# First projections as one loop over tiles, and the delta-rule blocks in two halves of eight heads

### What does this kernel compute?

```python
q, k, v = heads(x @ Wq), l2norm(heads(x @ Wk)), heads(x @ Wv)
beta = 2.0 * sigmoid(x @ Wb)
q, k = rope(q), rope(k)
# per chunk of 64 rows, along the sequence, with a state S per head
A = tril(einsum('bhik,bhjk->bhij', K, K) * bt, -1)
rhs = V - einsum('bhck,bhkv->bhcv', K, S)
Vn = solve_triangular(eye + A, rhs, lower=True)
S = S + einsum('bhck,bhcv->bhkv', K * bt[..., None], Vn)
...
k = k * beta[..., None]
attn = softmax(causal(einsum('bqhd,bkhd->bhqk', q, k) * scale))
out = einsum('bhqk,bkhd->bqhd', attn, v_new) @ Wo
...
x = layernorm(x + out)     # then an FFN, a second attention, a mixture of experts
```

### Which lines change?

The projections become one loop per engine over tiles: in the turn of tile c, TensorE also transposes the queries of tile c-7 and the keys of tile c-8, and DVE and ACT copy these out in the same turn; the group's rotation steps are spread over the turns of the next group. The queries and keys have counters of their own. `x` is loaded in four parts of four tiles, the identity first. In the last group DVE instead of POOL does the key half of the sine products and the key rows.

In `delta_blocks` a unit is two tiles of 8 heads instead of one tile of 16: 8 units for heads 0 to 7, then 8 for heads 8 to 15. Each half has its own stores, loads, inversion and inverse loads; scratch layouts and packet lengths follow (runs of 8 x 16 floats, where there were 16 x 16). The core of the diff:

```diff
 # phase_qkv: sync
+            def load_x(q):
+                for b in range(B):
+                    sp.dma_start(g.X[R * b:R * b + R, G4 * q:G4 * q + G4, :], x_d[b, P * q:P * q + P].rearrange("(c i) d -> i c d", i=R)).then_inc(ld_x[q], 16)
+            sp.dma_start(g.idf[:, :], g.ident_d).then_inc(ld_i, 16)
+            load_x(0)
+            load_x(1)
             sp.dma_start(cosT[:, :, :], g.cos_d).then_inc(ld_c, 16)
             sp.dma_start(sinT[:, :, :], g.sin_d).then_inc(ld_c, 16)
+            load_x(2)
+            load_x(3)
...
 # scalar
+            transposed(0)
+            for c in range(NT + KLAG):
+                q, j = c // G4, c % G4
+                if c + 1 < NT:
+                    transposed(c + 1)
+                if c < NT:
+                    rows(c)
+                if j == 0 and 0 < q <= NG:
+                    exp(q - 1)
+                if j == 3 and 0 < q <= NG:
+                    k_rows(q - 1)
+                if c >= KLAG:
+                    k_operands(c - KLAG)
+                if j == 0 and 0 < q <= NG:
+                    root(q - 1)
...
 # vector (cosines_and_sums, beta_steps, keys and queries are the steps of the old group(q))
+            for c in range(NT + QLAG):
+                q, j = c // G4, c % G4
+                if c < NT:
+                    evac(c)
+                if QLAG <= c and (c < NT or j):
+                    q_operands(c - QLAG)
+                if 0 < q <= NG:
+                    if j == 0:
+                        cosines_and_sums(q - 1)
+                    if j == 1:
+                        beta_steps(q - 1)
+                        keys(q - 1)
+                        if q == NG:
+                            key_rows(dve, nc.vector, LAST)
+                    if j == 2:
+                        queries(q - 1)
+                if QLAG <= c and c >= NT and not j:
+                    q_operands(c - QLAG)
...
 # tensor
             xpose(0)
-            for c in range(NT):
+            for c in range(NT + KLAG):
                 if c + 1 < NT:
                     xpose(c + 1)
-                project(c)
-                if c % G4 == G4 - 1 and c >= G4:
-                    for j in range(G4):
-                        operands((c // G4 - 1) * G4 + j)
-            for j in range(G4):
-                operands((NG - 1) * G4 + j)
+                if c < NT:
+                    project(c)
+                if QLAG <= c < NT + QLAG:
+                    q_heads(c - QLAG)
+                if KLAG <= c:
+                    k_heads(c - KLAG)
...
 # delta_blocks: vector
+            for x in range(2):
+                dve.wait_ge(l_ok[x], 16 * 2 * B)
...
+                for j in range(CH - 1):
+                    n_m, n_i = j + 1, CH - 1 - j
+                    t = bcast(tmp[:, :], [[H2 * n_i, n_m], [n_i, H2], [1, n_i]])
+                    a = bcast(L[:, x, j, :, j + 1:], [[0, n_m], [CH, H2], [1, n_i]])
...
 # scalar
+            for u in range(NP):
+                act.wait_ge(uw_ps, u + 1)
+                uw_rows(nc.scalar.copy, u).then_inc(uw_ok[1], 1)
+                if u in (1, 3):
+                    load_inverse(act, u // 2 + 2, 1)
+            for n in (4, 5, 6):
                 load_inverse(act, n, 1)
...
 # sync
+            for y in range(4):
+                x, o = y // 2, y % 2 * NT // 2
                 for i in range(2):
+                    sp.wait_ge(at_ok[i], 8 * (y + 1))
+                sp.dma_start(g.gram_d[x, :, :, o * P:(o + NT // 2) * P], AT[:, x, :, o:o + NT // 2, :].rearrange("p f c n -> p f (c n)")).then_inc(gram_st[y], 16)
+                if y == 1:
                     load_blocks(sp, 0, 0)
+                    load_blocks(sp, 0, 1)
             load_blocks(sp, 1, 0)
...
+            for x in range(2):
+                sp.wait_ge(t_step, STEPS * (x + 1))
+                sp.dma_start(g.inv_d[x], T[:, x, :, :, :].rearrange("p m h i -> p (m h i)")).then_inc(inv_st, 16)
+                for n in range(NT4 * x, NT4 * x + NT4):
+                    load_inverse(sp, n, 0)
```

More of the change, by code:

```diff
@@ L108, in _ @@
                 sp.wait_ge(kk_sb, 2 * G4 * (q + 1))
-                for j in range(4 if q < NG - 1 else 2):
+                for j in range(4 if q < LAST else 2):
                     store_heads(sp, q, 1, SLOT * j + HD, HD)
@@ L137, in operands, with exp @@
                 nc.scalar.copy(QKT[q % 2][:, 4:8, :, o:o + R], ps[:, 6, :].rearrange("p (x b i) -> p x b i", x=4, b=B)).then_inc(kk_sb, 1)
-            for q in range(NG + 1):
-                for j in range(G4):
[L141 to L148, removed]
-                    for j in range(G4):
[L150 to L157, removed]
+            def exp(q):
+                be = g.beta[:, q * G4:(q + 1) * G4, :]
+                act.wait_ge(v_sb, (q + 1) * G4)
+                nc.scalar.activation(be, be, ACT.Exp, scale=-1.0).then_inc(bexp, 1)
@@ new lines, in root, with k_rows @@
+            def root(q):
+                act.wait_ge(ss_ok, q + 1)
+                act.wait_ge(pad_ok, 3)
+                nc.scalar.activation(ss[:, :, :], ss[:, :, :], ACT.Sqrt, bias=g.eps[:, 1:2]).then_inc(rs_ok, 1)
+            def k_rows(q):
+                act.wait_ge(kn_ok, q + 1)
+                nc.scalar.copy(g.VK[:, q * G4:(q + 1) * G4, :, HD:2 * HD], g.KBP[:, q * G4:(q + 1) * G4, :, 0:HD]).then_inc(kr_ok, 1)
+            transposed(0)
[13 more added lines that the diff above has]
+                    root(q - 1)
@@ L158, in _, with rope_views, sines @@
             act.wait_ge(kk_sb, 2 * G4 * NG)
             for j in (2, 3):
-                store_heads(act, NG - 1, 1, SLOT * j + HD, HD)
+                store_heads(act, LAST, 1, SLOT * j + HD, HD)
+        def rope_views(q):
+            rs = slice(q % 2 * G4, q % 2 * G4 + G4)
+            return qk[:, rs, :].rearrange("p c (h e) -> p c h e", e=HD), t2[:, :, :].rearrange("p c (h e) -> p c h e", e=HD)
+        def sines(engine, q, h):
+            qv, t2v = rope_views(q)
+            for lo, hi in ((0, 8), (8, 0)):
+                sv = bcast(sinT[:, q * G4:(q + 1) * G4, lo:lo + 8], [[HD, G4], [0, H], [1, 8]])
+                engine.tensor_tensor(t2v[:, :, h:h + H, lo:lo + 8], qv[:, :, h:h + H, hi:hi + 8], sv, ALU.mult).then_inc(sin_ok, 1)
@@ new lines, in key_rows @@
+        def key_rows(eng, engine, q):
+            gs = slice(q * G4, (q + 1) * G4)
+            eng.wait_ge(rs_ok, 2 * q + 2)
+            eng.wait_ge(rot_ok, 2 * q + 1)
+            kv = qk[:, q % 2 * G4:q % 2 * G4 + G4, D:].rearrange("p c (h e) -> p c h e", e=HD)
+            engine.tensor_tensor(g.KBP[:, gs, :, 0:HD], kv, bcast(ss[:, :, :], [[H, G4], [1, H], [0, HD]]), ALU.mult).then_inc(kn_ok, 1)
+            eng.wait_ge(kn_ok, q + 1)
+            eng.wait_ge(beta_ok, 2 * q + 2)
+            engine.tensor_tensor(g.KBP[:, gs, :, HD:2 * HD], g.KBP[:, gs, :, 0:HD], bcast(g.beta[:, gs, :], [[H, G4], [1, H], [0, HD]]), ALU.mult).then_inc(kb_ok, 1)
@@ L172, in evac, with q_operands, cosines_and_sums @@
                 nc.vector.tensor_copy(g.beta[:, c, :], ps[:, 4 + c % 2, D:D + H]).then_inc(v_sb, 1)
[L174 to L180, removed]
+            def q_operands(c):
+                q, o = c // G4, c % G4 * R
+                dve.wait_ge(qT_ps, c + 1)
+                if q >= 2 and c % G4 == 0:
+                    dve.wait_ge(g.q_st[q % 2], 16 * (q // 2))
+                nc.vector.tensor_copy(QKT[q % 2][:, 0:4, :, o:o + R], ps[:, 7, :].rearrange("p (x b i) -> p x b i", x=4, b=B)).then_inc(qt_sb, 1)
+            def cosines_and_sums(q):
                 dve.wait_ge(qk_sb, (q + 1) * G4)
                 if q == 0:
-                    dve.wait_ge(ld_c, 48)
+                    dve.wait_ge(ld_c, 32)
                 else:
                     dve.wait_ge(rot_ok, 2 * q)
[L186 to L191, removed]
+                cv = bcast(cosT[:, q * G4:(q + 1) * G4, :], [[HD, G4], [0, 2 * H], [1, HD]])
+                nc.vector.tensor_tensor(t1[:, :, :].rearrange("p c (h e) -> p c h e", e=HD), rope_views(q)[0], cv, ALU.mult).then_inc(cos_ok, 1)
                 dve.wait_ge(sq_ok, q + 1)
@@ L200, in group, with queries @@
                 nc.vector.reciprocal(ss[:, :, :], ss[:, :, :]).then_inc(rs_ok, 1)
+            def queries(q):
                 dve.wait_ge(pad_ok, 3)
                 if q:
[L203 to L221, removed]
+                    dve.wait_ge(qT_ps, q * G4)
+                nc.vector.tensor_tensor(qp[:, :, :, HD:2 * HD], t1[:, :, 0:D].rearrange("p c (h e) -> p c h e", e=HD),
+                                        t2[:, :, 0:D].rearrange("p c (h e) -> p c h e", e=HD), ALU.add).then_inc(rot_ok, 1)
@@ L223, in _ @@
         @block.gpsimd
         def _(pool):
-            def group(q):
-                gs = slice(q * G4, (q + 1) * G4)
+            pool.wait_ge(ld_c, 32)
+            for q in range(NG):
                 rs = slice(q % 2 * G4, q % 2 * G4 + G4)
-                qv = qk[:, rs, :].rearrange("p c (h e) -> p c h e", e=HD)
```

(133 more changed lines are left out.)

187 lines of the change are left out of this document (78 added, 109 removed).

### What does the profiler show before the change?

How to read it: one execution, slowest core, us unless ns; L and a number is a source line. 1 busy time by engine, 2 the same in 40 slices (tenths; PEclk the granted TensorE clock), 3 DMA queues, 4 the chain that set the end, 5 groups by cost and what they waited for, 6 DMA issues and landing times. The chain is left out here.

```text
span 1201.3 us, 25481 instructions
## 1 busy us (share of the span) xinstructions
PE 955.7 (80%) x10099; PEld 580.7 (48%) x10099; DVE 617.3 (51%) x2049; ACT 460.6 (38%) x1057; POOL 200.0 (17%) x374
## 2 busy tenths in 40 slices
PE   4675830366653999998999889878999998989997
PEld 2443730355442555554897345433555554854443
DVE  1544437322222777773543535510777772837665
ACT  1443520021111466664322775553366665540000
POOL 0545102110000233332000300000133332300000
PEclk9888555665555899999987999979799999989999
DMA  4043350311223033201000000000000000200000
GB/s 107 12 88 63 94 160 15 129 48 39 78 50 69 1 79 124 48 1 57 24 1 19 5 1 1 1 1 1 1 2 1 1 2 1 72 1 14 18 18 22
DMA packets 44654, 44.16 MB, mean 37 GB/s; under 512 B 9628, under 2 KB 38520, under 8 KB 43896
## 3 DMA queue, kind: packets, MB, share of 16 engines
q1 hardware_dynamic: 38952, 36.23, 11.6%
q10 hardware_dynamic: 5104, 4.74, 1.8%
q0 software_dynamic: 480, 1.57, 0.4%
HBM read 23.51 MB, written 14.81 MB: 32 GB/s over the span
## 5 line engine op out<-in xcount | busy, mean ns | idle before, releaser
L739 DVE CUSTOM_DVE_ANT_0 l_masked_scores<-psum,mask_q_rows 128x384 bf16<-128x384 f32 (+3 forms) x512 | 225.4, 488 | 74.5 <-PE psum L686 73.0
L761 ACT ACTIVATE l_probs<-psum 128x512 f32<-128x512 f32 (+1 forms) x384 | 181.4, 524 | 158.0 <-PE psum L672 156.3
L774 POOL TENSOR_SCALAR_AFFINE_SELECT l_probs<-l_probs 128x256 f32<-128x256 f32 x256 | 101.0, 407 | 424.3 <-ACT l_probs L761 424.0
L686 PE MATMUL psum<-kb_heads,q_heads 32*128 32x384 f32 (+3 forms) x512 | 112.9, 501 | 15.9 <-DVE l_neg_max_rows L728 14.3
L2006 PE MATMUL psum<-expert_w,rows_32k 128*128 128x512 f32 x256 | 116.7, 609 | 1.4 <-PEq L44 1.4
L686 PE MATMUL psum<-l_k_heads,l_q_heads 32*128 32x384 f32 (+3 forms) x512 | 114.0, 506 | 4.2 <-DVE l_neg_max_rows L728 2.7
L672 PE MATMUL psum<-l_q_and_max,l_k_heads 32*128 32x256 f32 (+3 forms) x512 | 111.9, 474 | 3.1 <-DVE l_q_and_max L745 2.9
L672 PE MATMUL psum<-l_q_and_max,kb_heads 32*128 32x256 f32 (+3 forms) x512 | 111.1, 468 | 3.0 <-DVE l_q_and_max L745 2.8
L704 PE MATMUL psum<-l_probs,rows_32k 128*32 128x512 f32 (+3 forms) x1024 | 95.9, 452 | 2.6 <-POOL l_probs L774 2.6
L672 PEld LDWEIGHTS psum<-l_q_and_max,l_k_heads 32*128 32x128 f32 x512 | 57.4, 188 | 58.5 <-ACT l_probs L761 32.9
L672 PEld LDWEIGHTS psum<-l_q_and_max,kb_heads 32*128 32x128 f32 x512 | 56.3, 185 | 58.8 <-ACT l_probs L761 33.1
(11 more groups left out here) (313 smaller groups left out, 1583.1 us busy)
## 6 DMA issues: line engine op xcount, KB each, us to landing
gram_scratch<-rows_32k SPq DMA_DIRECT2D x4, 1024.0 KB, 6.8
rows_32k<-v_new SPq DMA_DIRECT2D x128, 32.0 KB
x_rows<-in_L_attn_x_dram SPq DMA_DIRECT2D x4, 512.0 KB
heads_scratch<-rows_32k SPq DMA_DIRECT2D x2, 1024.0 KB, 5.4
heads_scratch<-q_kb_T SPq DMA_DIRECT2D x2, 1024.0 KB, 5.5
inverse_scratch<-block_inv SPq DMA_DIRECT2D x1, 2048.0 KB, 6.3
q_heads<-heads_scratch SPq DMA_DIRECT2D x2, 1024.0 KB, 6.9
ent_w<-in_L_ffn_ent_w_dram SPq DMA_DIRECT2D x2, 1024.0 KB
```

The costliest lines, as they stand in the source:

```text
L686: mm = nc.tensor.matmul(ps[:, row_bank(G, u, i), o:o + w], QT(b, gq)[r, t * P:(t + 1) * P], KT(b, gq)[r, 0:w], start=True, stop=True)
L739: last = nc.vector.tensor_tensor_reduce(out=junk[:, ROW_AT[G, u] % 2, i, o:o + w], in0=ps[:, row_bank(G, u, i), o:o + w], in1=g.maskq[:, N ...
L761: nc.scalar.activation(PT[:, G % 2, 2 * (u % 2) + i, o:o + w], ps[:, e_bank(G, u, i), 0:w], ACT.Exp, scale=SCALE).then_inc(x_ok, 1)
L774: last = nc.gpsimd.affine_select(out=d, in_=d, pattern=[[0, 2], [1, P]], compare_op=ALU.is_ge, fill=0.0, base=0, channel_multiplier=-1)
```

### How fast was the old version?

| what | us |
|---|---|
| time before, median of 3 (lowest, highest) | 1211.26 (1208.12, 1224.02) |
| the profiled execution, own time | 1202.99 |
| its span in the trace | 1201.3 |
| PE, DVE, ACT, POOL busy in the span | 955.7, 617.3, 460.6, 200.0 |

### Faster or slower?

New time over old: 0.9615, so faster.

The changed kernel takes 1158.7 us (median of 4 executions, 1155.37 to 1163.93) where the kernel before takes 1211.19 us (1208.12 to 1224.02): ratio 0.9615, interval 0.956 to 0.9669. Its profiled execution took 1160.36 us, with a span of 1158.6 us.

The account below looks back on a forecast made before the run. Up to the scan no engine is full: engines taking turns and two DRAM round trips bound the kernel. Terms 5 + 28 + 12 = 45 us off 1211 gave 1166 us, range 1148 to 1184 us.

Parts of the forecast that it names:

- an earlier start: At TensorE's wait for all of x: a quarter of x and the weights should do, starting 5 us earlier.
- the projections: Before the scan: groups two to four save 20 us in all, the work behind the last tile 8 us more.
- the delta blocks: Blocks and inverses through DRAM: processing in two halves overlaps trips and products with other work; net 12 us saved.
- A group of four tiles: In the projections: with operands lagging, the rotation runs under the projections; 16 to 18 us per group instead of 24.43.
- The stall forecast for the root and the sums: In each projection group: the root and the key sums may cost a stall of 1 to 2 us.
- The tail: Behind the last tile: loses part of GpSimd's chain and the operands of the group before; 8 us saved.
- a first round trip: In the delta blocks: the first DRAM trip starts some 15 us earlier, under the second half's Gram copies.
- The inversions: In the delta blocks: twice as many instructions for the inverses, estimated to cost 6 us more.
- the last 12 us trip stays: At the end of the delta blocks: the last trip, 12 us, remains on the path.
- the overlap of the first half's products with the second inversion: In the delta blocks: half of the products run under the second inversion; no size of its own given.
- The rival: Projections: mixed in-order queues keep groups at 22 us or more; with overlap lost too, 1196 us; no separate chance given.
- short packets: In the delta blocks: twice as many, shorter packets eat the overlap; part of the 1196 us case, no separate chance.

Follow-up runs that it names:

- the halves alone: Kernel before with only its delta_blocks replaced by the changed version, two halves of eight heads, and its projections kept; 1173.5 us, ratio 0.9711.

### Why was the prediction right on the time and wrong on two of its terms?

The forecast was 1166 us, the result 1158.7 us. The forecast took 45 us off the path to the scan (5 for an earlier start, 28 for the projections, 12 for the delta blocks), and the scan starts 52.6 us earlier: 6.4 for the start, 18.7 for the projections, 27.5 for the delta blocks. The projections were priced 9 us too high and the delta blocks 15 us too low; that the time came out within 8 us owes something to luck, since these errors point opposite ways.

Main cause of the outcome: two independent gains on the one chain that leads to the scan. With the new projections alone the scan started 26.4 us earlier and the kernel took 0.9777 of the time; with the halves alone 29.9 us earlier and 0.9711; both together 52.6 us earlier and 0.9615. That the two add up holds within the 3.5 us by which profiles of the same code differ.

- The start, forecast 5 us earlier, came 6.4 us earlier: TensorE's first transposition moved from 15.90 to 9.50 us.
- A group of four tiles, forecast at 16 to 18 us instead of 24.43 us, has a period of 16.73 us. From the first transposition to the last tile's q and k rows in SBUF it is 21.2 us less, where 20 was forecast. The reason given holds: TensorE had stood for the rotation, and now transposes older operands and projects the next tiles meanwhile. Its busy time in a group's period went from 18.11 of 24.43 us to 15.39 of 16.73 us, at granted clocks of 0.86 and 1.00. So 5.0 of the 7.7 us are idle time that went, and 2.7 us are about the same work at a higher clock, which the forecast did not name. The stall forecast for the root and the sums is there too, 1.23 us of TensorE waiting for ScalarE's copy.
- The tail, from the last tile's rows to the last copy of its group's query operands, was the failed step: "loses part of GpSimd's chain and the operands of the group before: 8 us more". It lost nothing, 27.2 us where it was 26.8, and to the last copy of the key operands, behind which the Gram products start, it grew from 28.6 to 31.4 us, which is where 2.1 us more went. The query transposes of tiles 9 to 11 and the key transposes of 8 to 11, which the lags of 7 and 8 tiles leave over, are still in it; how much they cost no run shows. GpSimd's chain was in part not lost but moved: DVE does the last group's key work and comes to its queries later. Given back to GpSimd, that work alone shortened the tail by 2.5 us at a like granted clock. And DVE's key sums now wait 1.78 us for GpSimd's square, which took 3.94 us beside DVE's cosines; the kernel before had no such wait in its tail. Across the tail TensorE is idle for up to 7 us at a time and its granted clock is 0.62.
- The delta blocks, which go through DRAM and back twice, were mis-sized: "Net 12 us", a net that was not added up from its parts, and 27.5 us came. What was forecast as a first round trip that starts "some 15 us earlier" made the wait of 21.18 us vanish altogether: with the first half's loads held back until all Gram blocks were stored, 14.9 us of wait came back, so 14.9 us were overlap, and 6.3 us are left to the smaller trip. The inversions cost 6.0 us more, as estimated. The stretch from the inversion to the scan, which the forecast left nearly as it was ("the last 12 us trip stays"), fell from 31.9 to 21.9 us: with the inverses held back until both halves were done it took 40.8 us, so that the overlap of the first half's products with the second inversion is worth 18.9 us. Without it the halves were 8.9 us slower there than the kernel before: 4.8 us because the same 512 products ran at a mean granted clock of 0.71 instead of 0.93, and 4.0 us of longer waits for loads. The forecast had seen this overlap and gave it too little.
- The rival, in-order queues of VectorE and ScalarE that hold TensorE so that a group still takes 22 us or more, did not come about: 16.73 us. Nor did short packets eat the overlap in the delta blocks: 27.5 us came.
- Behind the scan the two profiles differ by 9.9 us the wrong way. 8.4 us of them lie in the first attention, at a granted clock of 0.94 where it was 1.00, and they are not in the medians: less the scan's start they are 961.5 us before and 961.6 us after. A loss of a few us there is not excluded.

### What carries over to other kernels?

Where a serial stage goes through DRAM and back, halving the work lets one half's trip lie under the other half's compute; price it as the whole wait that the trip causes, less the finer instructions, and look at both ends of the stage, since the products behind it overlap too. A software pipeline with a lag moves its last tiles into the tail: work moved to the engine that the tail waits for can lengthen it, even if that engine is faster at it (here by 2.5 us in one pair of profiles, though a product of the key rows takes DVE 1.22 us and GpSimd 1.93 us). When two profiles differ in a stage that the diff does not touch, look at the granted clock and at the medians before making it a cost of the change.

### What did the runs show of the hardware that was not expected?

DVE's products of two SBUF tensors take longer when GpSimd works at the same time. In the projections of the kernel before, the groups by form show (after the bar: busy us, mean ns, then idle):

```profile
L189 DVE TENSOR_TENSOR rope_t<-rows_32k,rope_cos 128x2048 f32<-128x2048 f32 x3 | 6.8, 2283 | 0.0
...
L204 DVE TENSOR_TENSOR q_slot_rows<-rope_t 128x1024 f32<-128x1024 f32 x2 | 2.3, 1160 | 0.0
```

and in the changed kernel:

```profile
L231 DVE TENSOR_TENSOR rope_t<-rows_32k,rope_cos 128x2048 f32<-128x2048 f32 x3 | 8.9, 2961 | 0.0
L259 DVE TENSOR_TENSOR q_slot_rows<-rope_t 128x1024 f32<-128x1024 f32 x2 | 4.5, 2226 | 0.0
```

The same product of 128x1024 goes from 1160 to 2226 ns, the one of 128x2048 from 2283 to 2961 ns. The timeline of both engines in the changed kernel shows how:

```profile
53.01 1.93 POOL L201 TENSOR_TENSOR kb_slot_rows<-rows_32k,k_sumsq 128x1024 f32<-128x1024 f32 x1 [1.80 <-DVE k_sumsq L253]
...
53.80 2.23 DVE L259 TENSOR_TENSOR q_slot_rows<-rope_t 128x1024 f32<-128x1024 f32 x1
...
55.02 2.80 POOL L204 TENSOR_TENSOR kb_slot_rows<-kb_slot_rows,beta 128x1024 f32<-128x1024 f32 x1
...
74.12 2.59 DVE L231 TENSOR_TENSOR rope_t<-rows_32k,rope_cos 128x2048 f32<-128x2048 f32 x1
...
74.52 3.94 POOL L289 TENSOR_TENSOR rope_t<-rows_32k 128x1024 f32<-128x1024 f32 x1
78.42 2.45 POOL L194 TENSOR_TENSOR rope_t<-rows_32k,rope_sin 128x512 f32<-128x512 f32 x2
...
78.49 1.22 DVE L235 TENSOR_REDUCE k_sumsq<-rope_t 128x64 f32<-128x1024 f32 x1 [1.78 <-POOL rope_t L289]
```

The later of the two takes its own time counted from about the end of the earlier. GpSimd's product ends at 54.94 us, and DVE's ends 1.09 us after that, near its 1.16 us. GpSimd's next ends at 57.82 us, 1.79 us after DVE's, where it takes 1.93 us in the kernel before. GpSimd's square ends at 78.46 us, 1.75 us after DVE's cosines, where it takes 1.89 us elsewhere. So the rows look like one engine waiting for the other's instruction to end, and less like both running at a lower rate. In the kernel before it is GpSimd that waits: DVE's product started first, at 65.55 us, and kept its 1.16 us, and GpSimd's, at 65.71 us, took 2.79 us and ended 1.79 us after it. The sum, which reads one tensor, is not held: it took 1.22 us at 78.49 us with GpSimd at work, and 1.16 to 1.21 us with GpSimd idle.
The Trainium skill's GPSIMD Engine Reference (section Specifications) says that the two engines share their SBUF interfaces, and names DVE instructions with two SBUF inputs among those that contend; by that, the trace agrees, 1160 to 2226 ns with two inputs and 1.16 to 1.22 us with one.

The transposes of one operand tile took 0.60 us while TensorE was kept at work (granted clock 1.00) and 1.06 to 1.12 us after it had waited 7 us in the tail (granted clock 0.50 whenever it worked from there on): 2.4 and then 1.2 GHz.
The Trainium skill's TensorE: Matmul & The Clock Gate (Part 1) has these two levels and an idle engine falling to the lower one; the trace agrees, with 0.60 and 1.06 us.
